# A transformer layer on one NeuronCore: the FFN's chunks on TensorE in pairs instead of one by one

## The chip, the cores and the metric

One core of a Trainium2 chip. The time is what the device takes for one launch, in microseconds (us); lower is better. The kernel is written engine by engine: TensorE (PE; its weight loads are listed as PEld), VectorE (DVE), ScalarE (ACT), GpSimd (POOL) and SyncE (SP, which issues the DMAs). Each engine runs its own instructions in the order in which they are written, and waits on semaphores for the others.

## What is computed

128 graphs of 64 nodes with 384 features, all in float32. First a transformer layer per graph, and then two graph layers with their own attention, each block with a residual and a layer norm. The change is in the transformer layer:

```python
q, k, v = split_heads(x @ wq + bq), split_heads(x @ wk + bk), split_heads(x @ wv + bv)   # 8 heads of 48
attn = softmax(q @ k.T * scaling + adj)
x1 = rmsnorm(x + (attn @ v) @ wo + bo, alpha1, gamma1)
ff = silu(x1 @ w1 + b1) @ w2 + b2          # 384 -> 1536 -> 384
x2 = rmsnorm(x1 + ff, alpha2, gamma2)
x = layernorm(x + x2)
# then two graph layers on x, residual, layernorm
```

## The kernel before

The 8192 tokens are taken in 32 steps of 256 (two tiles of 128). `attention_block` holds the transformer layer, `graph_block` after it the graph layers. In `attention_block` each engine has a `body(i, a, f, e, n)`, which `pipeline` calls 34 times: the attention of step `a`, the output product and the FFN of step `f = a - 1`, the last norm of step `e = a - 2`, and the input of step `n` stand interleaved in one body. In 31 of the calls there is both an `a` and an `f`. The order on each engine is the order of the code, written by hand.

A product in float32 is made of three passes in the fp32r type: each operand is split in a rounded part (`_hi`) and the rest (`_lo`), and hi x hi, hi x lo and lo x hi are summed in PSUM.

The FFN has 12 chunks of 128 hidden features (`FC` = 12). For chunk c:

- `hidden_chunk(f, c)` on TensorE (line 331, in `product`): 9 matmuls of 256 columns into `hidden[:, c % 2]`. It waits for `h_tanh` of chunk c - 2, since there are two such buffers.
- `tanh_chunk` on ScalarE: `half` (line 565) and `tanh` (line 567) from `hidden`. `gate_chunk` on VectorE (line 731): their product, the silu.
- `round_chunk` on ScalarE (line 573): `h_hi`; `left_chunk` on VectorE (line 737): `h_lo`, the rest. There are four buffers of each (`DEPTH`).
- `down(f, c)` on TensorE (line 457): 6 matmuls of 384 columns, added to `y`. It waits for `h_rounded` and `h_left` of chunk c, and for c = 0 also for `y_added` of the step in front.

ScalarE and VectorE go through the chunks in turn, one slot each. In slot c ScalarE does `tanh_chunk(c)`, then `round_chunk(c - 1)`, then what the attention half has in that slot; VectorE does `gate_chunk(c)`, then `left_chunk(c - 1)`, then its own part:

```python
                    if f is not None:
                        tanh_chunk(f, c)
                        if c:
                            round_chunk(f, c - 1)
                    ...
                        if c == 1:
                            exps(a, 0)
                        if c == 2:
                            exps(a, 1)
                    ...
                        if c == 10:
                            round_heads(a, 1)
```

`exps` (line 537) are the exponentials of the softmax, `copy_probT` (line 542) and `round_heads` (line 548) take the results of transposes out of PSUM, and `norm_out` (line 577) writes the last norm. Between the chunks TensorE has the attention's small work: `transpose_probs` (line 412, four transposes a tile), `contexts` (line 430, 32 small matmuls) and `transpose_heads` (line 437, three transposes).

On TensorE `body` makes one up product for chunk c and then the down product of chunk c - 3 (`LAG` = 3); the last three down products follow at the end.

Of the kernel before, what the change touches and what calls it, by code (L numbers as in the profile page):

```python
# [22 lines left out]
FF = 1536  # L23
FC = FF // P
DEPTH = 4
LAG = 3
LAYERS = 2
MATS = 3
G_ROWS = LAYERS * MATS * KC
# [73 lines left out]
def attention_block(nc, x, xT, adj, weights, cols, rows, ident, mid, scratch, next_weights, next_in):  # L103
# [3 lines left out]
    with ctx:  # L107
# [212 lines left out]
        def _(pe):  # L320
# [6 lines left out]
            def product(out, left, right, ks):  # L327

                terms = [(k, u, w) for k in ks for u, w in ((0, 0), (0, 1), (1, 0))]
                for n, (k, u, w) in enumerate(terms):  # L330
                    mm = pe.matmul(out, left[u](k), right[w](k), start=(n == 0), stop=(n == len(terms) - 1))  # L331
                return mm
# [13 lines left out]
            def output(f):  # L346
                pe.wait_ge(c_rounded.sem, c_rounded.upto(f))
                pe.wait_ge(c_left.sem, c_left.upto(f))
                for t in range(TILES):
                    token_major(work[:, 2 + t, 0:D], ctxT_hi, ctxT_lo, t, WO).then_inc(o_ready.sem, 1)  # L350

            def queries(a, f):
                pe.wait_ge(xT_left.sem, xT_left.upto(a))
                pe.wait_ge(c_left.sem, c_left.upto(a - 1))
                for m in range(KC):
                    if m == 2 and f is not None:
                        pe.wait_ge(o_added.sem, o_added.upto(f, 0))
                    qk_chunk(WQ, m, m).then_inc(q_ready.sem, 1)

            def keys(a, f):  # L360
                if f is not None:
                    pe.wait_ge(o_added.sem, o_added.upto(f, 1))
                for m in range(KC):
                    if m == 1:
                        pe.wait_ge(q_act.sem, q_act.upto(a, 0))
                    if m == 2:
                        pe.wait_ge(q_dve.sem, q_dve.upto(a))
                    qk_chunk(WK, m, K_BANK[m]).then_inc(k_ready.sem, 1)

            def values(a, t):  # L370
                if t == 0:
                    pe.wait_ge(q_act.sem, q_act.upto(a, 1))
                else:
                    pe.wait_ge(k_copied.sem, k_copied.upto(a, 0))
                token_major(work[:, 2 + t, 0:D], xT_hi, xT_lo, t, WV).then_inc(v_ready.sem, 1)

            def transpose_x1(f, a):
                if a is not None:
                    pe.wait_ge(k_copied.sem, k_copied.upto(a))
                for t in range(TILES):  # L380
                    pe.wait_ge(x1_done.sem, x1_done.upto(f, t))
                    for k in range(KC):
                        mm = pe.transpose(wide[:, k * STEP + t * P:k * STEP + (t + 1) * P],
                                          res1[:, t, k * P:(k + 1) * P], idn[:, :])
                mm.then_inc(x1T_ready.sem, 1)

            def scores(a, t):
                pe.wait_ge(v_copied.sem, v_copied.upto(a, t))
                if t == 0:
                    pe.wait_ge(k_copied.sem, k_copied.upto(a))  # L390
                    pe.wait_ge(q_act.sem, q_act.upto(a))
                    pe.wait_ge(q_dve.sem, q_dve.upto(a))
                for h in range(HEADS):
                    own = [j for j, (head, _) in enumerate(PIECES) if head == h]
                    for j in own:
                        for g in range(2):
                            lanes = slice(g * NODES, (g + 1) * NODES)
                            tokens = slice(t * P + g * NODES, t * P + (g + 1) * NODES)
                            mm = pe.matmul(work[lanes, 2 + t, h * NODES:(h + 1) * NODES], q_piece[:, j, tokens],
                                           kT[:, PIECES[j][1], tokens], start=(j == own[0]), stop=(j == own[-1]))  # L400
                mm.then_inc(s_ready.sem, 1)

            def transpose_probs(a, f, t):
                pe.wait_ge(s_exp.sem, s_exp.upto(a, t))
                if t == 1:
                    pe.wait_ge(s_biased.sem, s_biased.upto(a, 1))
                elif f is not None:
                    pe.wait_ge(x1T_left.sem, x1T_left.upto(f))
                else:
                    pe.wait_ge(k_copied.sem, k_copied.upto(a))  # L410
                for j in range(PAIRS):
                    mm = pe.transpose(work[:, (0, 3)[t], j * P:(j + 1) * P],
                                      prob[:, t, 2 * j:2 * j + 2, :].rearrange("p h n -> p (h n)"), idn[:, :])
                mm.then_inc(pT_ready.sem, 1)
# [19 lines left out]
            def transpose_heads(a, t):  # L434
                pe.wait_ge(c_scaled.sem, c_scaled.upto(a, t))
                for k in range(KC):
                    mm = pe.transpose(turned[t][:, k, :], heads_out[:, t, k * P:(k + 1) * P], idn[:, :])
                mm.then_inc(cT_ready.sem, 1)

            def hidden_chunk(f, c):  # L440
                if c == 0:
                    pe.wait_ge(w_left, PIECES_FIRST + PIECES_LATE)
                    pe.wait_ge(x1T_rounded.sem, x1T_rounded.upto(f))
                    pe.wait_ge(x1T_left.sem, x1T_left.upto(f))
                pe.wait_ge(h_tanh.sem, h_tanh.upto(f, c - 2))
                product(hidden[:, c % 2, 0:STEP],
                        (lambda k: w1_hi[:, k, c * P:(c + 1) * P], lambda k: w1_lo[:, k, c * P:(c + 1) * P]),
                        (lambda k: x1T_hi[:, k, :], lambda k: x1T_lo[:, k, :]), range(KC)).then_inc(h_ready.sem, 1)

            def down(f, c):  # L450
                pe.wait_ge(h_rounded.sem, h_rounded.upto(f, c))
                pe.wait_ge(h_left.sem, h_left.upto(f, c))
                if c == 0:
                    pe.wait_ge(y_added.sem, y_added.upto(f - 1))
                for t in range(TILES):
                    for n, (hh, ww) in enumerate(((h_hi, w_hi), (h_hi, w_lo), (h_lo, w_hi))):
                        mm = pe.matmul(y[:, t, 0:D], hh[:, c % DEPTH, t * P:(t + 1) * P], ww[:, W2 + c, :],  # L457
                                       start=(c == 0 and n == 0), stop=(c == FC - 1 and n == 2))
                mm.then_inc(h_used.sem, 1)

            def body(i, a, f, e, n):
                if f is not None:
                    output(f)
                if a is not None:
                    queries(a, f)
                    keys(a, f)
                    values(a, 0)
                if f is not None:
                    transpose_x1(f, a)
                if a is not None:  # L470
                    values(a, 1)
                    scores(a, 0)
                    scores(a, 1)
                for c in range(FC):
                    if f is not None:
                        hidden_chunk(f, c)
                        if c >= LAG:
                            down(f, c - LAG)
                    if a is not None:
                        if c == 3:  # L480
                            transpose_probs(a, f, 0)
                        if c == 4:
                            transpose_probs(a, f, 1)
                        if c == 5:
                            contexts(a, 0)
                        if c == 7:
                            transpose_heads(a, 0)
                            contexts(a, 1)
                        if c == 9:
                            transpose_heads(a, 1)  # L490
                if f is not None:
                    for c in range(FC - LAG, FC):
                        down(f, c)

            pipeline(pe, body)

        @block.scalar
# [1020 lines left out]
```

## Time and profile before

| | |
|---|---|
| three runs, median (lowest to highest) | 2504.69 us (2503.51 to 2506.38) |
| the profiled execution | 2504.06 us |
| its span, first to last instruction | 2502.2 us |
| mean granted TensorE clock | 0.985 |
| busy: TensorE, its weight loads, VectorE, ScalarE, GpSimd | 95%, 92%, 71%, 52%, 37% |

All that follows is read from that one profiled execution. The transformer layer takes about the first 1480 us, the graph layers the rest. A step of the transformer layer takes 44.79 us (a GpSimd row of one step stands at 641.51 us, the same row of the next at 686.30). The rows are from the step whose FFN begins at 646.3 us; the steps between 200 and 1400 us are alike.

### The profile page before, as it was taken

How to read it: one execution, taken by the hardware profiler on the slowest of the kernel's cores; microseconds unless marked ns; L12 is line 12 of the kernel's file. 1: busy time of each engine (PE TensorE's matmuls, PEld its weight loads, DVE VectorE, ACT ScalarE, POOL GpSimd, SP SyncE). 2: the span in 40 equal slices, each digit the busy share in tenths (PEclk: the TensorE clock that was granted, in tenths of full speed). 3: DMA queues.
4: the chain of work that ended last, by engine and by line, in shares of the span. 5: the costliest groups of instructions: out<-in, count | busy, mean ns of one | idle time of the engine just before them, and what ended most of it. 6: DMA issues, size and time to landing. Idle time of an engine off the chain costs nothing. (4 is left out here: it accounts for less than half of the span.)

```text
span 2502.2 us, 59788 instructions
## 1 busy us (share of the span) xinstructions
PE 2375.9 (95%) x19520; PEld 2299.3 (92%) x19520; DVE 1778.8 (71%) x4035; ACT 1298.9 (52%) x3068; POOL 918.5 (37%) x1124
## 2 busy tenths in 40 slices
PE   5999999999999999999999959999999999999995
PEld 5999999999999999999999958999999999999995
DVE  5666566675666756667566547888888888888885
ACT  5555555555555555555555544444444444444443
POOL 1112121121211212112122114666666666666665
PEclk8999999999999999999999979999999999999998
DMA  5011110111101101011110020111111111111111
GB/s 176 20 37 33 31 35 26 37 33 31 36 26 37 33 31 36 26 37 33 31 36 27 24 105 27 42 42 42 42 42 43 46 44 42 42 42 42 49 41 39
DMA packets 98627, 102.81 MB, mean 41 GB/s; under 512 B 33056, under 2 KB 94752, under 8 KB 98336
## 3 DMA queue, kind: packets, MB, share of 16 engines
q1 hardware_dynamic: 98592, 102.36, 13.4%
q8 instruction: 20, 0.33, 0.1%
q14 instruction: 15, 0.12, 0.0%
HBM read 70.60 MB, written 25.17 MB: 38 GB/s over the span
## 5 line engine op out<-in xcount | busy, mean ns | idle before, releaser
L731 DVE SCALAR_TENSOR_TENSOR gate<-tanh,half 128x256 f32<-128x256 f32 x384 | 163.5, 426 | 381.3 <-ACT tanh L567 377.3
L829 POOL TENSOR_SCALAR power<-power 128x2 f32<-128x2 f32 x64 | 14.2, 221 | 1084.8 <-ACT squares L553 1084.8
L1094 PE MATMUL g_banks<-g_w_hi,g_hT_hi 128*128 128x384 f32 x1152 | 397.6, 345 | 3.3 <-issue 3.3
L1094 PE MATMUL g_banks<-g_w_lo,g_hT_hi 128*128 128x384 f32 x1152 | 389.4, 338 | 0.0
L1094 PE MATMUL g_banks<-g_w_hi,g_hT_lo 128*128 128x384 f32 x1152 | 388.9, 338 | 0.0
L565 ACT ACTIVATE half<-hidden,col 128x256 f32<-128x256 f32 x384 | 182.5, 475 | 344.0 <-PE hidden L331 344.0
L331 PE MATMUL hidden<-x1T_hi,w_hi 128*128 128x256 f32 x1152 | 348.8, 303 | 2.1 <-DVE x1T_lo L723 2.1
L331 PE MATMUL hidden<-x1T_lo,w_hi 128*128 128x256 f32 x1152 | 325.1, 282 | 0.0
L1403 POOL TENSOR_TENSOR g_side_lo<-g_side,g_side_hi 128x384 fp32r<-128x384 f32 x256 | 259.7, 1035 | 175.9 <-ACT g_side_hi L1190 175.9
L331 PE MATMUL hidden<-x1T_hi,w_lo 128*128 128x256 f32 x1152 | 324.1, 281 | 0.0
L1190 ACT ACTIVATE g_side_hi<-g_side 128x384 fp32r<-128x384 f32 x256 | 124.5, 524 | 327.1 <-DVE g_side L1310 327.1
L457 PE MATMUL y<-w_hi,h_hi 128*128 128x384 f32 x768 | 262.3, 342 | 0.0
L457 PE MATMUL y<-w_hi,h_lo 128*128 128x384 f32 x768 | 259.5, 338 | 0.0
L457 PE MATMUL y<-w_lo,h_hi 128*128 128x384 f32 x768 | 259.2, 337 | 0.0
L331 PEld LDWEIGHTS hidden<-x1T_hi,w_hi 128*128 128x128 f32 x1152 | 217.3, 189 | 13.4 <-issue 2.5
L1094 PEld LDWEIGHTS g_banks<-g_w_hi,g_hT_hi 128*128 128x128 f32 x1152 | 216.8, 188 | 4.1 <-issue 3.9
L331 PEld LDWEIGHTS hidden<-x1T_lo,w_hi 128*128 128x128 f32 x1152 | 218.9, 190 | 0.0
L331 PEld LDWEIGHTS hidden<-x1T_hi,w_lo 128*128 128x128 f32 x1152 | 217.6, 189 | 0.0
L1094 PEld LDWEIGHTS g_banks<-g_w_lo,g_hT_hi 128*128 128x128 f32 x1152 | 217.1, 188 | 0.0
L1094 PEld LDWEIGHTS g_banks<-g_w_hi,g_hT_lo 128*128 128x128 f32 x1152 | 216.8, 188 | 0.0
L1292 DVE SCALAR_TENSOR_TENSOR g_sided<-g_att,g_share,g_mask 128x128 f32<-128x128 f32 x384 | 202.8, 596 | 2.2
L567 ACT ACTIVATE tanh<-hidden,col 128x256 f32<-128x256 f32 x384 | 180.5, 470 | 0.0
(145 smaller groups left out, 6234.2 us busy)
## 6 DMA issues: line engine op xcount, KB each, us to landing
xT_in<-in_xT SPq DMA_DIRECT2D x32, 384.0 KB, 3.2
x_in<-in_x SPq DMA_DIRECT2D x32, 384.0 KB, 3.1
mid<-normed SPq DMA_DIRECT2D x32, 384.0 KB, 2.5
g_m_in<-mid SPq DMA_DIRECT2D x32, 384.0 KB, 3.2
g_m_res<-mid SPq DMA_DIRECT2D x32, 384.0 KB, 3.2
out<-g_result SPq DMA_DIRECT2D x32, 384.0 KB, 2.5
scratch<-scratch SPq DMA_DIRECT2D x128, 50.0 KB, 1.9
scratch<-in_weights SPq DMA_DIRECT2D x15, 384.0 KB, 5.5
```

The source lines that it names most:

```text
L331: mm = pe.matmul(out, left[u](k), right[w](k), start=(n == 0), stop=(n == len(terms) - 1))
L457: mm = pe.matmul(y[:, t, 0:D], hh[:, c % DEPTH, t * P:(t + 1) * P], ww[:, W2 + c, :], start=(c == 0 and n == 0), stop=(c == FC - 1 and n = ...
L565: act.activation(half[:, c % 2, :], hidden[:, c % 2, 0:STEP], ACT.Identity, bias=col[:, C_B1 + c:C_B1 + c + 1], scale=0.5)
L567: act.activation(tanh[:, c % 2, :], hidden[:, c % 2, 0:STEP], ACT.Tanh, bias=col[:, C_B1 + c:C_B1 + c + 1], scale=0.5).then_inc(h_tanh.sem, 1)
L731: dve.scalar_tensor_tensor(out=gate[:, c % 2, :], in0=tanh[:, c % 2, :], scalar=1.0, in1=half[:, c % 2, :], op0=ALU.add, op1=ALU.mult).the ...
L829: pool.tensor_scalar(power[:, :], power[:, :], 1.0 / D, RMS_EPS, ALU.mult, ALU.add).then_inc(ready.sem, 1)
L1094: mm = pe.matmul(banks[:, 3 + n % 3, 0:D], x[:, k, t * P:(t + 1) * P], w[:, r + k, :], start=(q == 0), stop=(q == len(terms) - 1))
L1190: act.activation(side_hi[l][:, t, s, :], side[l][:, t, s, :], ACT.Copy).then_inc(side_rounded[l].sem, 1)
L1292: ins = dve.scalar_tensor_tensor(out=sided[l][:, t, s, :], in0=att[l][:, t, :], scalar=share[l][:, t:t + 1], in1=mask[:, M_SIDES + s, :], ...
L1403: pool.tensor_tensor(side_lo[l][:, t, s, :], side[l][:, t, s, :], side_hi[l][:, t, s, :].bitcast(F32), ALU.subtract).then_inc(side_left[l] ...
```

## The change

TensorE goes through the chunks two at a time: two up products, then the two down products of the pair in front. The last two down products follow at the end. The parts of the attention half move to the even chunks: both groups of `transpose_probs` stand behind the first two down products, the first `contexts` behind the pair 4 and 5, and so on. The other engines' code isn't touched, and no operation is added or removed.

```diff
-LAG = 3
...
-                for c in range(FC):
+                for c in range(0, FC, 2):
                     if f is not None:
                         hidden_chunk(f, c)
-                        if c >= LAG:
-                            down(f, c - LAG)
+                        hidden_chunk(f, c + 1)
+                        if c:
+                            down(f, c - 2)
+                            down(f, c - 1)
                     if a is not None:
-                        if c == 3:
+                        if c == 2:
                             transpose_probs(a, f, 0)
+                            transpose_probs(a, f, 1)
                         if c == 4:
-                            transpose_probs(a, f, 1)
-                        if c == 5:
                             contexts(a, 0)
-                        if c == 7:
+                        if c == 6:
                             transpose_heads(a, 0)
                             contexts(a, 1)
-                        if c == 9:
+                        if c == 8:
                             transpose_heads(a, 1)
                 if f is not None:
-                    for c in range(FC - LAG, FC):
-                        down(f, c)
+                    down(f, FC - 2)
+                    down(f, FC - 1)
```

Two places in TensorE's order, in the body of the loop. In these rows `hidden` is the result of an up product, `y` that of a down product, and `work<-idn,scratch` a transpose of the probabilities; the first row of a product carries its waits, and its other rows are left out. Lines of the changed kernel are one lower, since the line of `LAG` is gone.

The first place is around the first down products. Before, from the up product of chunk 3:

```order
L331 MATMUL hidden<-x1T_hi,w_hi 128x256 [waits a_h_tanh]
...
L454 ISA [waits a_h_left,a_h_rounded]
L457 MATMUL y<-w_hi,h_hi 128x384 [waits a_y_added]
...
L412 MATMUL work<-idn,scratch 128x128 [waits a_x1T_left,a_s_exp]
...
L331 MATMUL hidden<-x1T_hi,w_hi 128x256 [waits a_h_tanh]
...
L457 MATMUL y<-w_hi,h_hi 128x384 [waits a_h_left,a_h_rounded]
...
L412 MATMUL work<-idn,scratch 128x128 [waits a_s_biased,a_s_exp]
```

With the change, from the same product:

```order
L330 MATMUL hidden<-x1T_hi,w_hi 128x256 [waits a_h_tanh]
...
L453 ISA [waits a_h_left,a_h_rounded]
L456 MATMUL y<-w_hi,h_hi 128x384 [waits a_y_added]
...
L456 MATMUL y<-w_hi,h_hi 128x384 [waits a_h_left,a_h_rounded]
...
L411 MATMUL work<-idn,scratch 128x128 [waits a_x1T_left,a_s_exp]
...
L411 MATMUL work<-idn,scratch 128x128 [waits a_s_biased,a_s_exp]
...
L330 MATMUL hidden<-x1T_hi,w_hi 128x256 [waits a_h_tanh]
```

The down product of chunk 1 has moved ahead of the first transposes and of the up product of chunk 4; it stands directly behind that of chunk 0.

The second place is the end of the chunks. Before, from the up product of chunk 10 on (`down` of chunk 7, the up product of chunk 11, then `down` of chunks 8, 9, 10):

```order
L331 MATMUL hidden<-x1T_hi,w_hi 128x256 [waits a_h_tanh]
...
L457 MATMUL y<-w_hi,h_hi 128x384 [waits a_h_left,a_h_rounded]
...
L331 MATMUL hidden<-x1T_hi,w_hi 128x256 [waits a_h_tanh]
...
L457 MATMUL y<-w_hi,h_hi 128x384 [waits a_h_left,a_h_rounded]
...
L457 MATMUL y<-w_hi,h_hi 128x384 [waits a_h_left,a_h_rounded]
...
L457 MATMUL y<-w_hi,h_hi 128x384 [waits a_h_left,a_h_rounded]
```

With the change, from the same up product on (the up product of chunk 11, then `down` of chunks 8, 9, 10):

```order
L330 MATMUL hidden<-x1T_hi,w_hi 128x256 [waits a_h_tanh]
...
L330 MATMUL hidden<-x1T_hi,w_hi 128x256 [waits a_h_tanh]
...
L456 MATMUL y<-w_hi,h_hi 128x384 [waits a_h_left,a_h_rounded]
...
L456 MATMUL y<-w_hi,h_hi 128x384 [waits a_h_left,a_h_rounded]
...
L456 MATMUL y<-w_hi,h_hi 128x384 [waits a_h_left,a_h_rounded]
```

The down product of chunk 7 has moved in front of the up product of chunk 10, so nothing stands between the last two up products.

## Rows read from the trace of the kernel before

**Rows 1.** The page: span, and busy time of TensorE and its weight loads.

```profile
span 2502.2 us, 59788 instructions
...
PE 2375.9 (95%) x19520; PEld 2299.3 (92%) x19520; DVE 1778.8 (71%) x4035; ACT 1298.9 (52%) x3068; POOL 918.5 (37%) x1124
```

**Rows 2.** Busy time by stretch: five engines (instructions), clock, DMA share, GB/s.

```profile
400.00:600.00 200.00, 200.00 (x1909) 194.72 (x1909) 129.00 (x270) 113.15 (x279) 41.22 (x51) 1.00 0.11 33
```

**Rows 3.** Timeline, chunks 0 to 4: start us, length us, engine, line, instruction.

```profile
648.13 0.47 ACT L567 ACTIVATE tanh<-hidden,col 128x256 f32<-128x256 f32 x1
...
648.44 0.28 PE L331 MATMUL hidden<-x1T_hi,w_lo 128*128 128x256 f32 x1
648.65 0.19 PEld L331 LDWEIGHTS hidden<-x1T_hi,w_hi 128*128 128x128 f32 x1
648.65 0.38 PE L331 MATMUL hidden<-x1T_hi,w_hi 128*128 128x256 f32 x1
...
648.87 0.28 PE L331 MATMUL hidden<-x1T_lo,w_hi 128*128 128x256 f32 x1
...
649.96 0.63 ACT L537 ACTIVATE scratch<-scratch 128x512 f32<-128x512 f32 x1
...
650.29 0.42 DVE L737 TENSOR_TENSOR h_lo<-gate,h_hi 128x256 fp32r<-128x256 f32 x1
...
650.48 0.47 ACT L565 ACTIVATE half<-hidden,col 128x256 f32<-128x256 f32 x1
...
650.96 0.19 PEld L457 LDWEIGHTS y<-w_hi,h_hi 128*128 128x128 f32 x1
...
651.50 0.64 ACT L537 ACTIVATE scratch<-scratch 128x512 f32<-128x512 f32 x1
...
651.74 0.43 DVE L737 TENSOR_TENSOR h_lo<-gate,h_hi 128x256 fp32r<-128x256 f32 x1
...
652.11 0.60 PE L412 MATMUL work<-idn,scratch 128*128 128x128 f32 x4
...
652.47 0.37 PE L331 MATMUL hidden<-x1T_hi,w_hi 128*128 128x256 f32 x1
652.67 0.28 PE L331 MATMUL hidden<-x1T_lo,w_hi 128*128 128x256 f32 x1
```

**Rows 4.** Timeline, chunks 10 and 11, from the end of the up product of 10.

```profile
669.11 0.34 PE L457 MATMUL y<-w_hi,h_hi 128*128 128x384 f32 x1
...
669.31 0.47 ACT L565 ACTIVATE half<-hidden,col 128x256 f32<-128x256 f32 x1 [1.31 <-PE hidden L331]
...
669.68 0.47 ACT L567 ACTIVATE tanh<-hidden,col 128x256 f32<-128x256 f32 x1
...
670.16 0.28 PE L331 MATMUL hidden<-x1T_hi,w_hi 128*128 128x256 f32 x1
...
670.34 0.49 ACT L548 ACTIVATE ctxT_hi<-work 128x384 fp32r<-128x384 f32 x1
...
671.23 0.34 PE L457 MATMUL y<-w_hi,h_hi 128*128 128x384 f32 x1
...
671.43 0.48 ACT L565 ACTIVATE half<-hidden,col 128x256 f32<-128x256 f32 x1 [0.60 <-PE hidden L331]
...
672.65 0.42 DVE L737 TENSOR_TENSOR h_lo<-gate,h_hi 128x256 fp32r<-128x256 f32 x1
...
673.18 0.19 PEld L457 LDWEIGHTS y<-w_hi,h_hi 128*128 128x128 f32 x1
...
673.35 0.34 PE L457 MATMUL y<-w_hi,h_hi 128*128 128x384 f32 x1
```

**Rows 5.** Timeline, chunk 4: from the end of its up product.

```profile
653.62 0.34 PE L457 MATMUL y<-w_hi,h_hi 128*128 128x384 f32 x1
653.82 0.47 ACT L565 ACTIVATE half<-hidden,col 128x256 f32<-128x256 f32 x1 [0.65 <-PE hidden L331]
...
655.04 0.42 DVE L737 TENSOR_TENSOR h_lo<-gate,h_hi 128x256 fp32r<-128x256 f32 x1
```

## The prediction, made before the change had run

> **What bounds the kernel now.** Start with the page: TensorE is busy 95% of a span of 2502.2 us and its weight loads 92% [rows 1]. Busy shares are averages, so next take the stretch that holds the change. Between 400 and 600 us TensorE is busy for all 200.00 us at full clock, while VectorE and ScalarE work 129 and 113 us of it [rows 2]. The first block is thus set by TensorE's own stream: whatever delays one product delays everything behind it, and nothing later gives it back. The second question is whether TensorE really never waits. A matmul row is longer than the distance to the next row (a down product's are 0.34 us long, and twelve of them stand between 671.23 and 673.35, 0.177 us apart [rows 4]), so short waits don't show as idle time; they show as gaps between starts, and as a weight load that begins late. The timeline of one step shows both.
>
> I write up(c) for `hidden_chunk`, down(c) for `down`. An up product lasts 1.07 us, a down product 1.05 to 1.06 us: up(11) starts at 670.16 after down(7) at 669.11, down(8) at 671.23, down(10) at 673.35 after two of them [rows 4]. A load normally starts with the matmul in front of it (down(10): both at 673.18 [rows 4]), so it is ready in time when nothing holds it.
>
> Held loads exist already. tanh(0) ends at 648.13 + 0.47 = 648.60, and the first load of up(2) begins at 648.65 [rows 3]; it should have begun at 648.44 with the last matmul of up(1). The two first matmuls of up(2) stand at 648.65 and 648.87 instead of 0.12 us apart (nine in 1.07), so the first really runs about 0.11 us after its load. I use this rule below: **a held product starts 0.11 us after its load.** The up products up(0) to up(3) are not moved, so those waits stay.
>
> **The change, part by part.** It adds or removes no matmul, transfer or pass: only TensorE's order moves.
>
> *Deadlines of the ups.* up(c) needs tanh(c-2). In a pair of ups with two downs between pairs there are always at least two products between, more than 2 us, against 1.04 us from the end of an up to the end of its tanh (653.62 to 653.82, then 0.37 + 0.47 [rows 4, 5]). Cost: nothing.
>
> *Deadlines of the downs.* down(c) needs the rounding of chunk c on ScalarE and its remainder `h_lo` on VectorE. Both engines take that work only behind tanh(c+1) and gate(c+1). So down(c) hangs on up(c+1), not on up(c). Let T be the start of what follows up(c+1) on TensorE. For up(4), T is 653.62; ScalarE starts at 653.82 and `h_lo` of chunk 3 ends at 655.04 + 0.42 = 655.46, T + 1.84 [rows 5]. For up(11) it is 671.23 and 673.07, again T + 1.84 [rows 4]. Behind that comes the wait itself.
>
> What does the wait cost? The lowest row is 0.05 us (tanh(0) to the load of up(2)); the highest 0.25 us (`h_lo` of chunk 0 ends at 650.29 + 0.42 = 650.71, the load of down(0) begins at 650.96; down(0) has three waits, the other downs two) [rows 3]. Nearest is down(10): two waits, `h_lo` ends at 673.07, load at 673.18 with no gap behind it [rows 4]. I take its 0.11 us and keep 0.05 and 0.25 for the range.
>
> Before, an odd down(c) had down, up, and at times transposes, behind up(c+1). Now it has one up and one down: 1.07 + 1.05 = 2.12 us. Its load is wanted at the latest 0.11 us earlier, T + 2.01, and is free at T + 1.84 + 0.11 = T + 1.95. So down(3), (5), (7) and (9) just pass, with 0.06 us to spare. That holds only where ScalarE is free when up(c+1) ends. At two places it isn't.
>
> *First place, down(1).* ScalarE does the exponentials of tile 0 (649.96, 0.63 us) between tanh(1) and chunk 2, so its work on chunk 2 starts at 650.48 and `h_lo` of chunk 1 ends only at 651.74 + 0.43 = 652.17 [rows 3]. Before, down(1) stood behind the transposes and up(4), at 653.62, and this cost nothing. Now it follows down(0) directly, at the time when the transposes start today: 652.11. Load at 652.17 + 0.11 = 652.28, product at 652.39: **0.28 us held** (0.22 to 0.42 with the other two waits). The cover that is gone is one group of transposes and one up product.
>
> *Second place, down(10).* `round_heads(a, 1)` stands on ScalarE behind chunk 10: 670.34, 0.49 us [rows 4]. Before, a down product stood between up(10) and up(11), so ScalarE was done and idle before up(11) ended. Now up(11) follows at once. Let U be the end of up(10), 669.11. ScalarE's instructions follow one another 0.11 us before the end of the last (half at 669.31 lasts 0.47, tanh begins at 669.68), so it is free for chunk 11 at 670.34 + 0.38 = U + 1.61, where up(11) would let it begin at U + 1.07 + 0.20 = U + 1.27. From there `h_lo` of chunk 10 ends 1.64 us later (671.43 to 673.07), at U + 3.25. Load U + 3.36, product U + 3.47. down(8) and down(9) are through at U + 1.07 + 2.12 = U + 3.19. **0.28 us held** (again 0.22 to 0.42).
>
> *The other moved steps.* The other short ScalarE extras (second exponentials, `copy_probT`, `norm_out`, the first `round_heads`) delay odd chunks whose down now stands two products further back: more than 1 us of cover each. The second group of transposes, which moves ahead of up(4), needs the exponentials that end at 651.50 + 0.64 = 652.14 [rows 3]; down(1) alone keeps TensorE past 653. The transposes of the heads and `contexts` keep the same products in front of them or one more. No transfer is triggered from the moved places except through values that come at about the same time.
>
> *Sum.* Both holds occur in every step that has an attention half and an FFN half: 31 of the 33 in which either runs (the last FFN step has no exponentials and no heads). 31 x (0.28 + 0.28) = 17.4 us. Nothing absorbs them, since TensorE has no other slack in the step [rows 2]. Against the profiled execution, 2504.06 us (span 2502.2 and 1.9 around it), that makes 2521.5; that run lies 0.6 us below the median of 2504.69, so I predict **2522 us**. With waits of 0.05 and 0.25 us: 13.6 and 26.0 us, 2518 to 2531.
>
> **Rivals.**
> *One hold only.* If either place has cover that I don't see (ScalarE quicker there by 0.3 us), 31 x 0.28 = 8.7 us: 2513. For it: each term rests on one ScalarE delay. Against: the first place is read directly from ends that do not move. Chance 0.09.
> *More holds.* The four odd downs have 0.06 us. If a wait that really holds costs 0.25 us as at down(0), they are held 0.08 us each and the two others 0.42: 31 x (0.84 + 0.32) = 36 us, 2541. For it: the 0.11 was read where nothing was held. Against: down(0) has a third wait. Chance 0.09.
> *No change.* The loads and matmuls are as many and as large as before, and where TensorE is full their sum sets the time [rows 1, 2]; then 2505. This needs `h_lo` of chunk 1 to end at 651.89, 0.28 us earlier than its row, and that of chunk 10 as much earlier. The Trainium skill, "Perfetto Trace Analysis", section "Identifying the Most-Contended Engine", says to judge TensorE's headroom by the busy share of its weight loads rather than by matmul busy time; by that rule 92% before and after would mean the same time. The rows agree that it is the busiest load stream, but that share doesn't see which product waits. Chance 0.08.
> *Not slower, and a little faster.* The two groups of four transposes become one. Today up(4) behind a group shows its first two matmuls 0.20 us apart (652.47, 652.67) instead of 0.12, and a group takes 0.36 us [rows 3]. If one regrouping saves between 0.08 and all 0.36 us, that is 2.5 to 11 us: 2502 to 2494. It decides only if both holds together stay below that, so if they are absent. Against: the 0.20 is what four transposes 0.11 us apart need from 652.11. Chance 0.04, of which 0.03 faster.
>
> **How the numbers follow.** The forecast has 0.70, one hold 0.09, more holds 0.09, no change 0.08, regrouping 0.04. The likeliest case alone spans 2518 to 2531; with one hold and the lower part of more holds the range is 2512 to 2532. A change of 0.2% (5 us) is about what a measurement of this kernel can tell from none. Slower by more: 0.70 + 0.09 + 0.09 = 0.88; within: 0.08 + 0.01 = 0.09; faster: 0.03.
>
> **What would show it.** In the profile after: the first load of down(1) and of down(10) begins about 0.11 us behind the end of the `h_lo` before it and 0.3 us later than the matmul in front of it; the waits of the weight loads name `y` on `h_lo`, some 62 times; down(3) to down(9) begin without a gap; `half` of chunk 11 starts 0.34 us later behind up(11) than before; a step takes about 0.56 us more; the second block (graph layers) stays as it is. The prediction is wrong if either hold is missing, if the four odd downs show late loads, or if the whole is within 5 us of before.

## The result, and the profile after

The changed kernel takes 2522.22 us (median of 4 runs, 2521.11 to 2524.31), the kernel before 2505.53 us beside it (4 runs, 2503.51 to 2507.66). The ratio is 1.0072, with a 95% interval of 1.0058 to 1.0086: slower by 0.7%, where 2522 us was predicted. The medians lie 16.7 us apart.

The head of the page of the changed kernel, against [rows 1]. The instructions are as many as before:

```profile
span 2520.0 us, 59788 instructions
...
PE 2389.1 (95%) x19520; PEld 2296.0 (91%) x19520; DVE 1776.2 (70%) x4035; ACT 1285.2 (51%) x3068; POOL 919.0 (36%) x1124
```

The shares tell next to nothing. The view of tile `y` tells in which block the time went (first and last start of the down products, us):

```profile
L456 PEld LDWEIGHTS y<-w_hi,h_hi x768: 186/188/188, 69.5 to 1494.8; 128*128 128x128 f32 x192
```

The same view of the kernel before has 68.7 to 1476.8. From the first down product to the last it was 1408.1 us, and is 1425.3: 17.2 us more. From the last one to the end of the span it was 2502.2 - 1476.8 = 1025.4 us, and is 2520.0 - 1494.8 = 1025.2: the graph layers are untouched. The other 0.8 us of the span stand ahead of the first down product (68.7 and 69.5). A step can be read from one GpSimd instruction that comes once in it:

```profile
649.59 1.83 POOL L849 TENSOR_TENSOR res<-res,row 128x768 f32<-128x768 f32 x1 [2.21 <-DVE res L718]
...
694.95 1.84 POOL L849 TENSOR_TENSOR res<-res,row 128x768 f32<-128x768 f32 x1 [2.21 <-DVE res L718]
```

That is 45.36 us a step, where it was 44.79: 0.57 us more, and 31 x 0.57 = 17.7 us. Now the two places. The timeline of the changed kernel around down(1), against the second half of [rows 3]:

```profile
659.28 0.43 ACT L573 ACTIVATE h_hi<-gate 128x256 fp32r<-128x256 f32 x1
...
659.83 0.43 DVE L737 TENSOR_TENSOR h_lo<-gate,h_hi 128x256 fp32r<-128x256 f32 x1
...
660.03 0.34 PE L456 MATMUL y<-w_hi,h_lo 128*128 128x384 f32 x1
...
660.37 0.19 PEld L456 LDWEIGHTS y<-w_hi,h_hi 128*128 128x128 f32 x1 [0.32 <-issue]
660.40 0.41 PE L456 MATMUL y<-w_hi,h_hi 128*128 128x384 f32 x1
...
660.65 0.34 PE L456 MATMUL y<-w_lo,h_hi 128*128 128x384 f32 x1
```

The last matmul of down(0) starts at 660.03, so down(1)'s load would start there too. `h_lo` of chunk 1 ends at 659.83 + 0.43 = 660.26, and the load begins at 660.37, 0.11 us later, as it was worked out. The second matmul stands 0.25 us behind the first instead of 0.175: the load again.

The timeline around up(11) and down(10), against [rows 4]:

```profile
679.61 0.34 PE L456 MATMUL y<-w_hi,h_hi 128*128 128x384 f32 x1
...
679.76 0.49 ACT L548 ACTIVATE ctxT_hi<-work 128x384 fp32r<-128x384 f32 x1
...
680.13 0.49 ACT L565 ACTIVATE half<-hidden,col 128x256 f32<-128x256 f32 x1
...
680.84 0.44 ACT L573 ACTIVATE h_hi<-gate 128x256 fp32r<-128x256 f32 x1
...
681.36 0.42 DVE L737 TENSOR_TENSOR h_lo<-gate,h_hi 128x256 fp32r<-128x256 f32 x1
...
681.51 0.34 PE L456 MATMUL y<-w_hi,h_lo 128*128 128x384 f32 x1
681.89 0.19 PEld L456 LDWEIGHTS y<-w_hi,h_hi 128*128 128x128 f32 x1 [0.36 <-ACT h_hi L573]
681.92 0.41 PE L456 MATMUL y<-w_hi,h_hi 128*128 128x384 f32 x1
```

up(11) is through at 679.61, but ScalarE has just got to `round_heads` at 679.76; `half` of chunk 11 starts at 680.13, 0.52 us behind the end of its product, where it was 0.20. `h_lo` of chunk 10 ends at 681.78, and the load comes at 681.89, 0.38 us behind the matmul in front of it.

An odd down product in the middle, down(3) of the same step:

```profile
664.89 0.42 DVE L737 TENSOR_TENSOR h_lo<-gate,h_hi 128x256 fp32r<-128x256 f32 x1
...
665.44 0.34 PE L456 MATMUL y<-w_hi,h_lo 128*128 128x384 f32 x1
665.44 0.19 PEld L456 LDWEIGHTS y<-w_hi,h_hi 128*128 128x128 f32 x1
665.61 0.34 PE L456 MATMUL y<-w_hi,h_hi 128*128 128x384 f32 x1
```

`h_lo` ends at 665.31, the load stands with the matmul in front of it at 665.44, and down(3) follows 0.17 us later: not held, but by hundredths of a microsecond.

The list of waits (us in total, times, longest) has two rows that weren't there before:

```profile
PEld y L456 <- ACT h_hi L573: 10.6, 31, 0.4
PEld y L456 <- issue: 10.1, 31, 0.3
```

31 and 31: the two places, once in each step that has both halves. The names are not those that I had forecast (`h_lo`). In the rows above the load follows the end of `h_lo`, while `h_hi` was done about 0.5 us before that (659.28 + 0.43 = 659.71 and 680.84 + 0.44 = 681.28). So the engine named here isn't the one that came last, and at the other place none is named.

### The profile page after: what moved, and what is told of

It reads as the page before. It is cut to its first block and busy times, and to the rows that moved or that the text cites. A ratio compares the mean times of both kernels' runs of the same rounds, so it can differ in the third digit from the quotient of the medians.

```text
span 2520.0 us, 59788 instructions
## 1 busy us (share of the span) xinstructions
PE 2389.1 (95%) x19520; PEld 2296.0 (91%) x19520; DVE 1776.2 (70%) x4035; ACT 1285.2 (51%) x3068; POOL 919.0 (36%) x1124
```

## The experiments

**Does each hold stand by itself?** Three kernels, each the changed one with an edit that takes a hold away and leaves the pairs. The first moves the late ScalarE and VectorE work of the heads one slot back:

```diff
-                        if c == 10:
+                        if c == 11:
                             round_heads(a, 1)
...
-                        if c == 10:
+                        if c == 11:
                             left_heads(a, 1)
```

> The changed kernel, with round_heads(a, 1) on ScalarE and left_heads(a, 1) on VectorE one slot later (11 instead of 10). Theory of the two holds: ScalarE is free when the up product of chunk 11 ends, so h_lo of chunk 10 ends about 0.33 us earlier, the hold of down(10) goes, that of down(1) stays: 31 x 0.28 = 8.7 us less than the changed kernel, about 2513.5 us, ratio to before 1.0035. Rival, the pairs themselves cost the time (two ups or two downs in a row run slower on TensorE): no change, 2522 us, ratio 1.007. Rival, only the first hold counts and the second is hidden at the step's end: 2522 us.

Measured: 2515.62 us, ratio to before 1.0040 (1.0026 to 1.0054). The row of down(10) is gone, that of down(1) is left:

```profile
PEld y L456 <- issue: 10.2, 31, 0.3
```

The second puts the transposes in front of down(1):

```diff
-                            down(f, c - 1)
+                            if c > 2 or a is None:
+                                down(f, c - 1)
                     if a is not None:
                         if c == 2:
                             transpose_probs(a, f, 0)
                             transpose_probs(a, f, 1)
+                            if f is not None:
+                                down(f, 1)
```

> The changed kernel, with down(1) behind both groups of transposes instead of in front of them. Theory of the two holds: the eight transposes take about 0.88 us, so down(1) wants to start some 0.6 us after its operand is there; its hold goes, that of down(10) stays: 8.7 us less than the changed kernel, about 2513.5 us, ratio to before 1.0035. Rival, the pairs themselves cost the time: 2522 us, ratio 1.007.

Measured: 2515.87 us, ratio 1.0040 (1.0026 to 1.0054). Here the other row is left:

```profile
PEld y L456 <- ACT h_hi L576: 10.3, 31, 0.4
```

The third has both edits.

> The changed kernel with both edits: round_heads and left_heads of tile 1 one slot later, and down(1) behind the transposes. The pairs stay. Theory of the two holds: both holds gone, 2505 us, ratio to before 1.000 (0.998 to 1.002). Rival, the pairs cost the time: 2522 us. A theory of one common cause: one of the two edits alone gives as much as both.

Measured: 2506.91 us (11 runs), ratio 1.0006 (0.9997 to 1.0015). No weight load of `y` is among its waits, and a step of it takes 688.76 - 643.97 = 44.79 us, as before the change:

```profile
643.97 1.84 POOL L852 TENSOR_TENSOR res<-res,row 128x768 f32<-128x768 f32 x1 [2.21 <-DVE res L721]
...
688.76 1.83 POOL L852 TENSOR_TENSOR res<-res,row 128x768 f32<-128x768 f32 x1 [2.21 <-DVE res L721]
```

The three together: each hold costs about 9 us (2515.62 - 2506.91 = 8.7 and 2515.87 - 2506.91 = 9.0). They add up as far as the intervals tell: the ratio to before is 1.0072 with both holds, 1.0040 with either and 1.0006 with none. The step, read from the same GpSimd row, says so more closely. With one hold it takes 692.69 - 647.63 = 45.06 us and 691.87 - 646.80 = 45.07 us, half-way between 44.79 with none and 45.36 with both:

```profile
647.63 1.84 POOL L849 TENSOR_TENSOR res<-res,row 128x768 f32<-128x768 f32 x1 [2.21 <-DVE res L718]
...
692.69 1.83 POOL L849 TENSOR_TENSOR res<-res,row 128x768 f32<-128x768 f32 x1 [2.21 <-DVE res L718]
```

```profile
646.80 1.84 POOL L852 TENSOR_TENSOR res<-res,row 128x768 f32<-128x768 f32 x1 [2.21 <-DVE res L721]
...
691.87 1.84 POOL L852 TENSOR_TENSOR res<-res,row 128x768 f32<-128x768 f32 x1 [2.21 <-DVE res L721]
```

The pairs themselves cost nothing that can be measured. The theory that two ups or two downs in a row run slower on TensorE falls.

**How much cover have the other odd downs?** An extra ScalarE copy, to delay them on purpose. Its first form stood in front of the chunk, in the loop over the chunks:

```diff
                     if f is not None:
+                        if c in (4, 6, 8, 10):
+                            act.activation(spare[:, :], idn[:, 0:64], ACT.Copy)
                         tanh_chunk(f, c)
```

> The changed kernel with one more ScalarE instruction (a copy of 128x64 into a tile that nobody reads) in front of chunks 4, 6, 8 and 10 of each step; the output is unaffected. It delays ScalarE by its distance x to the next instruction, by my estimate 0.2 us. Theory: the four odd downs have 0.05 us to spare, so each is now held x - 0.05, and down(10) is held x longer: 31 x (4 x 0.15 + 0.2) = 25 us more than the changed kernel, about 2547 us. Rival, the odd downs have more cover than I read: only down(10) pays, 31 x 0.2 = 6 us, 2528 us. Rival, ScalarE's delays don't reach TensorE: 2522 us.

Measured: 2521.9 us, ratio 1.0059 (1.0044 to 1.0075): as the changed kernel. This says nothing on the cover, since the experiment was badly built. The copy waits for nothing, so ScalarE does it at once and then waits for the up product all the same. Its timeline:

```profile
661.11 0.28 ACT L599 ACTIVATE spare<-idn 128x64 f32<-128x64 f32 x1
663.67 0.47 ACT L566 ACTIVATE half<-hidden,col 128x256 f32<-128x256 f32 x1 [2.29 <-PE hidden L331]
```

The second form stands between `half` and `tanh`, behind the wait, in both orders of TensorE:

```diff
                 act.activation(half[:, c % 2, :], ...)
+                if c in (4, 6, 10):
+                    act.activation(spare[:, :], idn[:, :], ACT.Copy)
                 act.activation(tanh[:, c % 2, :], ...)
```

> The changed kernel with the extra ScalarE copy (128x128 into a tile that nobody reads) between half and tanh of chunks 4, 6 and 10, where it stands behind the wait for the up product and can't run early; the output is unaffected. It delays ScalarE there by x, by my estimate 0.22 us (its length less 0.11). Theory: down(3), down(5) and down(9) have 0.05 us to spare, so each is held x - 0.05, and down(10) x longer: 31 x (3 x 0.17 + 0.22) = 23 us more than the changed kernel, about 2545 us, ratio to before 1.016. Rival, the odd downs have cover that I don't see: only down(10) pays, 31 x 0.22 = 7 us, 2529 us.

> The kernel before (chunks one by one) with the same extra copy in the same three chunks; the output is unaffected. Theory: there each down product has at least one product more between it and the up product on which it hangs, and ScalarE is idle before the next chunk, so the delay is covered: 2505 us, ratio 1.000. Rival, such a delay costs TensorE time in either order, by the semaphores or by ScalarE itself: 31 x 3 x 0.22 = 20 us more, 2525 us.

Measured: 2534.25 us in pairs, ratio 1.0120 (1.0105 to 1.0136); 2503.02 us one by one (10 runs), ratio 0.9995 (0.9986 to 1.0005). So the same delay is free in the old order (no weight load of `y` is in its list of waits) and costs in the new one: that part stands. The size was wrong: 2534.25 - 2522.22 = 12 us more than the changed kernel, not 23. The waits in pairs:

```profile
PEld y L457 <- issue: 27.1, 127, 0.3
...
PEld y L457 <- ACT h_hi L576: 12.8, 31, 0.4
```

There are now four such holds a step under "issue" instead of one, so the three odd downs are held, and the rival that they have more cover falls. The rows around the load of down(3):

```profile
667.87 0.30 ACT L569 ACTIVATE spare<-idn 128x128 f32<-128x128 f32 x1
668.07 0.47 ACT L570 ACTIVATE tanh<-hidden,col 128x256 f32<-128x256 f32 x1
...
669.25 0.34 PE L457 MATMUL y<-w_hi,h_lo 128*128 128x384 f32 x1
669.45 0.19 PEld L457 LDWEIGHTS y<-w_hi,h_hi 128*128 128x128 f32 x1 [0.18 <-issue]
```

The copy of 0.30 us delays `tanh` by 668.07 - 667.87 = 0.20 us. The load begins 0.20 us behind the matmul in front, with 0.18 us of idle time ahead of it (as 0.32 goes with 0.34 at down(1)), and the product is 0.20 + 0.11 - 0.175 = 0.135 us late. The list agrees: beyond the 10.1 us of down(1) it has 27.1 - 10.1 = 17.0 us over 96 more, three in each of the 32 FFN steps, 0.18 us each. down(10) grew only from 10.6 to 12.8 us, 0.07 us each instead of 0.22. What I had missed: down(9) stands in front of down(10), and when it is held, down(10) comes that much later and needs to wait only for the rest. By this a step is 3 x 0.135 + 0.07 = 0.475 us longer, and 31 of them 14.7 us.

Measured were 12 us, because something else differs too. The rows of `half` of chunk 1 in four kernels: before, changed, delayed in pairs, delayed one by one.

```profile
648.92 0.47 ACT L565 ACTIVATE half<-hidden,col 128x256 f32<-128x256 f32 x1 [0.32 <-PE hidden L331]
...
657.01 0.47 ACT L565 ACTIVATE half<-hidden,col 128x256 f32<-128x256 f32 x1 [0.33 <-PE hidden L330]
...
660.84 0.47 ACT L566 ACTIVATE half<-hidden,col 128x256 f32<-128x256 f32 x1 [0.24 <-PE hidden L331]
...
648.24 0.47 ACT L566 ACTIVATE half<-hidden,col 128x256 f32<-128x256 f32 x1 [0.24 <-PE hidden L332]
```

In both kernels with the copy ScalarE's wait for up(1) is 0.09 us shorter, though the copy stands in none of the chunks 0 to 3. Why, no run here shows. up(3) needs `tanh` of chunk 1 and down(0) needs `h_lo` of chunk 0, which both come from this slot, so a step of these two kernels gains about 0.09 us. From the GpSimd row of the sixth step to that of the 28th:

| | 22 steps (us) | one step (us) |
|---|---|---|
| before | 1268.33 - 283.33 = 985.00 | 44.77 |
| changed | 1284.33 - 286.93 = 997.40 | 45.34 |
| delayed, in pairs | 1293.34 - 287.91 = 1005.43 | 45.70 |
| delayed, one by one | 1266.24 - 283.58 = 982.66 | 44.67 |

The two delayed kernels are 22.77 us apart and the two without a copy 12.40 us. The delay alone thus costs the pairs 10.37 us in 22 steps, 0.47 us a step, as added up above. Holds on one chain don't add up when they hang on the same delay.

**Can the first transposes fill a hold that was there before?** down(0) was held 0.09 us in the old order too.

```diff
+                        if c == 3 and a is not None:
+                            transpose_probs(a, f, 0)
                         if c >= LAG:
                             down(f, c - LAG)
...
-                        if c == 3:
+                        if c == 3 and f is None:
                             transpose_probs(a, f, 0)
```

> The kernel before with the first group of transposes in front of down(0) instead of behind it. down(0) was held 0.09 us there (its load at 650.96 instead of 650.87), and the transposes' own operand is there at 650.59. Theory: the transposes fill the hold, 31 x 0.09 = 2.8 us less, 2502.5 us, ratio 0.999; a step 0.09 us shorter. Rival, the held wait of the first transposes costs as much: no change.

Measured: 2502.82 us (11 runs), ratio 0.9995 (0.9986 to 1.0004). The expected 0.999 lies inside, and so does no change: by the times it is open. The profiled execution speaks for the theory. The first row is the start of up(0) before, the others are this kernel's:

```profile
646.30 0.39 PE L331 MATMUL hidden<-x1T_hi,w_hi 128*128 128x256 f32 x1
...
645.37 0.38 PE L331 MATMUL hidden<-x1T_hi,w_hi 128*128 128x256 f32 x1
...
650.06 0.60 PE L412 MATMUL work<-idn,scratch 128*128 128x128 f32 x4
...
650.39 0.19 PEld L457 LDWEIGHTS y<-w_hi,h_hi 128*128 128x128 f32 x1
...
652.63 0.34 PE L457 MATMUL y<-w_hi,h_hi 128*128 128x384 f32 x1
```

The load of down(0) begins with the last of the four transposes (650.06 + 3 x 0.11 = 650.39), so it isn't held, and from the start of up(0) to down(1) it is 652.63 - 645.37 = 7.26 us, where it was 653.62 - 646.30 = 7.32 [rows 5]. A step takes 44.70 us, 0.07 us less than the mean of 44.77 before, of the 0.09 us that were expected; ScalarE's wait for up(1) is as long as before here (0.33 us). It is one profiled execution, and none of these versions is measurably faster than the kernel before.

## Why the prediction was right

*TensorE is the bound of the block, and nothing gives a hold back.* Right: 0.57 us a step (0.56 in the mean of 22 steps), and 17.2 us between the first and the last down product, where 17.4 us had been added up.

*down(c) hangs on up(c+1).* Right (the copy in chunk 4 held down(3)), and the point on which all else rests: moving the downs closer to their own up products would have looked harmless, since down(1) still has three products between it and up(1).

*First place.* 0.28 us was forecast with a wait of 0.11 us. The load came 0.11 us behind `h_lo` and 0.34 us behind the matmul in front of it; the product then runs at 0.34 + 0.11 - 0.175 = 0.28 us late. The edit that covers it gave back 8.7 us (2515.62 to 2506.91).

*Second place.* 0.28 us was forecast; the load 0.38 us late in this step makes 0.38 + 0.11 - 0.175 = 0.31 us, and the edit gave back 9.0 us, 0.29 us a step. ScalarE's delay was 0.32 us (0.52 less 0.20), where 0.34 had been worked out.

*The odd downs pass.* Right, and as narrowly as stated: in the delayed kernel 0.20 us more on ScalarE made down(3) 0.135 us late, so 0.065 us was to spare, where 0.06 had been worked out. The prediction counts too few products behind up(c+1) in the old order, a down and an up: the loop made up(c+3) before down(c), so for down(3), (5) and (7) two downs and two ups stood there. No term of the sum uses that.

*The rivals.* One hold only, more holds, no change: none happened. The expected saving from one group of transposes instead of two doesn't show either: with both holds away the time is that of before (1.0006, interval from 0.9997), where that rival had 2.5 us or more to gain.

*The range.* 2512 to 2532 was wide for what happened. That 2522 meets the median to a fraction of a microsecond is partly luck: the difference is 16.7 us where 17.4 was forecast, its interval reaches from 14.5 to 21.5 us, and the kernel before measured 2505.53 us beside it instead of the 2504.69 on which the forecast stood. The widest term was the wait between `h_lo` and the load (0.05 to 0.25 us); the value read from the one down product with two waits was exact: 0.11 us at both places.

*What was off.* The forecast of what the list of waits would show: it has 62 holds, but names `h_hi` and "issue".

## What to carry to other kernels

When the order of a saturated engine is changed, look for the operand's true chain on the engines that make it: here they work in slots, so a result hangs on the next slot's input, and the distance that counts is from that input, not from the product itself. Then look for slots in which a helper engine has something extra to do; a regrouping that fits on average fails there. And a delay inserted as a test must stand behind the wait that starts the chain, or it runs for free ahead of it.

## What the runs showed of the hardware

A held product is later than its wait alone makes it. Without a hold down(1) would have started 0.175 us behind 660.03, at 660.20. Its load began at 660.37, 0.17 us after that, and the product ran another 0.11 us later. A load that isn't held begins with the matmul in front (both at 665.44 for down(3)), and its product follows that matmul 0.17 us later. A hold of 0.28 us leaves next to no idle time in the matmul rows: down(1)'s first matmul is listed at 660.40, and the one in front of it, from 660.03 on and 0.34 us long, ends at 660.37 by its row. It shows in the rows of the loads, as 0.32 us of idle time, and in the distance from the first matmul to the second, 0.25 instead of 0.175 us.

The same wait need not take the same time in two kernels whose code is the same around it: ScalarE's wait for up(1) ended with 0.24 us of idle time in the two kernels with the copy inside later chunks, and with 0.32 to 0.33 us without it. A difference of 0.09 us a step is about 3 us of the whole, so kernels that differ by so little are compared step by step.
